# Last expert layer: the down product as three single-pass products in 74 of 128 units

## The edit

Units of blocks 1 and 2 with c < 10 or c > 20, and all units of block 3, are "parted" (21 + 21 + 32 = 74). In them the down product is three products of fp32r operands: high weights with high and low moving rows, low weights with high moving rows. ACT makes the high part of `hidden` (a Copy), DVE the low part (a subtraction), each behind that engine's own work on the following unit. The down weights are split once, in block 0, by ACT (four Copies at c = 21, 23, 25, 27) and POOL (four subtractions). The `hidden` ring goes from 3 to 4, with rings of 3 for the two parts.

```diff
+    PARTED = kind == "gelu"
-    RING, MIDDLE, HIDDEN = SHARE_RING, 3, 3
+    RING, MIDDLE, HIDDEN = SHARE_RING, 3, 4 if PARTED else 3
+    PAIRS = 3
...
+        def parted(n):
+            t, c = divmod(n, N)
+            return PARTED and t > 0 and (t == LAST or c < 10 or c > 20)
...
# POOL
+                if PARTED:
+                    for g in range(len(GROUPS)):
+                        raw, at = down_group(g)
+                        pool.wait_ge(down_cast, g + 1)
+                        pool.tensor_tensor(down_low[:, at, :], raw[:], down_high[:, at, :], ALU.subtract).then_inc(down_split, 1)
...
# PE
-                    pe.matmul(ps_acc[:], down(c), hidden[:, n % HIDDEN, :], start=(c == 0),
-                              stop=(c == N - 1 and kind != "gelu")).then_inc(hid_used, 1)
+                    if parted(n):
+                        if parted_to(n) == 1:
+                            pe.wait_ge(down_split, len(GROUPS))
+                        k = parted_to(n) - 1
+                        pe.wait_ge(hid_split, k + 1)
+                        pe.matmul(ps_acc[:], down_high[:, c, :], hid_high[:, k % PAIRS, :], start=(c == 0), stop=False)
+                        pe.matmul(ps_acc[:], down_high[:, c, :], hid_low[:, k % PAIRS, :], start=False, stop=False)
+                        pe.matmul(ps_acc[:], down_low[:, c, :], hid_high[:, k % PAIRS, :], start=False, stop=False).then_inc(hid_used, 1)
+                    else:
+                        pe.matmul(ps_acc[:], down(c), hidden[:, n % HIDDEN, :], start=(c == 0),
+                                  stop=(c == N - 1 and kind != "gelu")).then_inc(hid_used, 1)
...
# ACT
+                def cast_hidden(n):
+                    if n < 0 or not parted(n):
+                        return
+                    k = parted_to(n) - 1
+                    act.wait_ge(hid_ready, n + 1)
+                    if k >= PAIRS:
+                        before = [i for i in range(n) if parted(i)][k - PAIRS]
+                        act.wait_ge(hid_used, before + 1 + before // N)
+                    nc.scalar.activation(hid_high[:, k % PAIRS, :], hidden[:, n % HIDDEN, :], ACT.Copy).then_inc(hid_cast, 1)
...
                         unit(n)
+                    if PARTED and t == 0 and 21 <= c < 21 + 2 * len(GROUPS) and c % 2:
+                        cast_down((c - 21) // 2)
+                    cast_hidden(n - 1)
                     if t < LAST and c == 4:
                         root(t + 1)
...
+                cast_hidden(UNITS - 1)
                 keep_y(LAST)
...
# DVE
+                def split_hidden(n):
+                    if n < 0 or not parted(n):
+                        return
+                    k = parted_to(n) - 1
+                    dve.wait_ge(hid_cast, k + 1)
+                    dve.tensor_tensor(hid_low[:, k % PAIRS, :], hidden[:, n % HIDDEN, :], hid_high[:, k % PAIRS, :], ALU.subtract).then_inc(hid_split, 1)
...
                     unit(n)
+                    split_hidden(n - 1)
                     if t and c == 4:
                         add_y(t - 1)
```

More of the change, by code:

```diff
@@ L626, in moe @@
         hidden = sb("hidden", [PART, HIDDEN, BLOCK])
+        if PARTED:
+            hid_high, hid_low = (sb(n, [PART, PAIRS, BLOCK], FP32R) for n in ("hidden_high", "hidden_low"))
+            down_high, down_low = (sb(n, [PART, N, DIM], FP32R) for n in ("down_high", "down_low"))
         y = sb("y", [PART, BLOCK])
@@ L645, in moe, with parted_to, down_group @@
         acc_kept, y_turned, x_added = sem("acc_kept"), sem("y_turned"), sem("x_added")
+        if PARTED:
+            down_cast, down_split, hid_cast, hid_split = (sem(n) for n in ("down_cast", "down_split", "hid_cast", "hid_split"))
+        def parted(n):
+            t, c = divmod(n, N)
+            return PARTED and t > 0 and (t == LAST or c < 10 or c > 20)
+        def parted_to(n):
+            return sum(parted(k) for k in range(n + 1))
+        def down_group(g):
+            first, count = GROUPS[g]
+            raw = o.down if g == 0 else rest_down[:, first - FIRST:first - FIRST + count, :]
+            return raw, slice(first, first + count)
         def experts_to(n):
@@ L838, in unit, with cast_down @@
                                              bias=bias_up[:, c:c + 1]).then_inc(act_ready, 1)
+                def cast_down(g):
+                    raw, at = down_group(g)
+                    act.wait_ge(o.down_in if g == 0 else down_in[g], 16)
+                    nc.scalar.activation(down_high[:, at, :], raw[:], ACT.Copy).then_inc(down_cast, 1)
+                def cast_hidden(n):
[7 more added lines that the diff above has]
+                    nc.scalar.activation(hid_high[:, k % PAIRS, :], hidden[:, n % HIDDEN, :], ACT.Copy).then_inc(hid_cast, 1)
                 for n in range(S):
@@ L920, in _ @@
                         o.route(dve, t + 1, c - 13, logits)
+                split_hidden(UNITS - 1)
                 add_y(LAST)
```

## The computation

```python
gate_logits = jnp.einsum('bsd,de->bse', x, Wg) + bg
gate_probs = jax.nn.softmax(gate_logits, axis=-1)
topk_probs, topk_idx = jax.lax.top_k(gate_probs, 2)
topk_probs = topk_probs / jnp.sum(topk_probs, axis=-1, keepdims=True)
weights = jnp.einsum('bske,bsk->bse', jax.nn.one_hot(topk_idx, 8, dtype=x.dtype), topk_probs)
h = jnp.einsum('bsd,edf->bsef', x, W1) + b1      # 8 experts, 128 -> 512
h = jax.nn.gelu(h, approximate=False)
y = jnp.einsum('bsef,efd->bsed', h, W2) + b2     # 512 -> 128
return jnp.einsum('bsed,bse->bsd', y, weights)
```

## Where the time went without the edit

| what | before |
|---|---|
| median of 3 runs (lowest to highest) | 1851.74 us (1850.71 to 1852.6) |
| profiled execution: time, span | 1850.07 us, 1848.3 us |
| mean granted PE clock, share of full speed | 0.956 |
| PE busy over the span | 1670.4 us (90%) |
| last expert layer: Gelus, first and last start | 1629.4 and 1834.4 us |
| Gelu 128x512, ACT, 128 of them, mean | 691 ns |
| multiplication by the share 128x512, DVE, 128 of them, mean | 709 ns |
| split of x, DVE, in one block: high part, low part (each 128x512) | 0.42 and 0.69 us |
| other work of DVE in units 0 to 9 of block 1: statistics, aggregates, variance, add of y, reciprocal, norm | 0.87, 0.38, 0.17, 0.75, 0.17, 1.12 us |
| ACT at the square root of block 1: table load, root, table load | 1.28, 0.20, 1.28 us |
| turned norm copied out by ACT (128x512), block 1 | 0.60 us, ACT idle 5.47 us before it, until PE had turned it |

### One profiled run, no edit

One profiled execution on the slowest core, in us unless ns is written; L12 is line 12 of the kernel. 1 busy time (PEld: TensorE's weight loads), 2 busy tenths in 40 slices (PEclk: granted clock), 3 DMA queues, 4 the chain that ended last, 5 costly groups with the idle time before them and its releaser, 6 DMA issues. The chain is left out here.

```text
span 1848.3 us, 27822 instructions
## 1 busy us (share of the span) xinstructions
PE 1670.4 (90%) x9319; PEld 1280.7 (69%) x9319; DVE 1232.1 (67%) x3493; ACT 844.7 (46%) x2018; POOL 321.2 (17%) x321
## 2 busy tenths in 40 slices
PE   5388895898899997999989999997999999989998
PEld 2266563677566665899966666664999999956564
DVE  6978757667466645378757667665888888855553
ACT  3855654555344444565644323223333333355443
POOL 4776651210100000144431000000000000010000
PEclk9598997899999998999999999998999999999999
DMA  3000000000978891000245646621000100021111
GB/s 111 1 13 1 1 1 17 31 1 4 199 150 152 153 152 42 6 1 8 43 155 123 159 86 124 123 63 42 24 1 2 25 1 1 1 92 41 41 40 40
DMA packets 58294, 104.91 MB, mean 57 GB/s; under 512 B 9375, under 2 KB 13447, under 8 KB 58152
## 3 DMA queue, kind: packets, MB, share of 16 engines
q1 hardware_dynamic: 57048, 101.89, 25.4%
q10 hardware_dynamic: 1104, 1.24, 0.3%
HBM read 100.68 MB, written 2.42 MB: 56 GB/s over the span
## 5 line engine op out<-in xcount | busy, mean ns | idle before, releaser
L767 PE MATMUL L_ffn_ps_acc<-L_ffn_hidden,L_ffn_down 128*128 128x512 f32 x640 | 325.6, 593 | 0.7 <-DVE L_ffn_hidden L904 0.4
L1292 ACT ACTIVATE L_xattn_prob<-L_xattn_ps_s,L_xattn_less 128x154 f32<-128x154 f32 (+1 forms) x384 | 195.4, 518 | 271.7 <-DVE L_xattn_less L1331 271.5
L1258 PE MATMUL L_xattn_ps_o<-L_xattn_values,L_xattn_probT 128*128 128x128 f32 (+1 forms) x1920 | 245.8, 275 | 0.5 <-DVE x_tokens L1379 0.5
L1258 PEld LDWEIGHTS L_xattn_ps_o<-L_xattn_values,L_xattn_probT 128*128 128x128 f32 (+1 forms) x1920 | 229.4, 192 | 0.8 <-issue 0.7
L1331 DVE TENSOR_REDUCE L_xattn_less<-L_xattn_ps_s 128x1 f32<-128x616 f32 (+1 forms) x192 | 153.4, 799 | 88.8 <-PE L_xattn_ps_s L263 86.5
L261 PE MATMUL L_ffn_ps_h<-L_ffn_x_high,L_ffn_up_high 128*128 128x512 f32 x224 | 152.5, 681 | 6.6 <-POOL L_ffn_up_low L695 6.6
L888 DVE TENSOR_TENSOR L_ffn_gated<-L_ffn_middle,L_ffn_ps_h 128x512 f32<-128x512 f32 x132 | 90.6, 686 | 96.5 <-PE L_ffn_ps_h L263 56.6
L904 DVE TENSOR_TENSOR L_ffn_hidden<-L_ffn_middle,L_ffn_share 128x512 f32<-128x512 f32 x128 | 88.7, 709 | 96.7 <-ACT L_ffn_middle L837 80.0
L830 ACT ACTIVATE L_ffn_middle<-L_ffn_ps_h 128x512 f32<-128x512 f32 x132 | 77.8, 598 | 164.1 <-PE L_ffn_ps_h L263 162.1
L261 PE MATMUL L_ffn_ps_h<-L_ffn_x_high_odd,L_ffn_up_high 128*128 128x512 f32 x224 | 152.3, 680 | 0.0
L767 PEld LDWEIGHTS L_ffn_ps_acc<-L_ffn_hidden,L_ffn_down 128*128 128x128 f32 x640 | 118.3, 189 | 31.6 <-issue 4.5
(11 more groups left out here) (557 smaller groups left out, 3615.1 us busy)
## 6 DMA issues: line engine op xcount, KB each, us to landing
L_ffn_share<-L_ffn_shares SPq DMA_DIRECT2D x64, 512.0 KB, 11.0
L_ffn_share_rest<-L_ffn_shares SPq DMA_DIRECT2D x64, 512.0 KB, 16.1
L_ffn_share<-L_ffn_shares SPq DMA_DIRECT2D x32, 256.0 KB, 3.4
L_ffn_up<-L_ffn_ups SPq DMA_DIRECT2D x14, 512.0 KB, 5.8
L_ffn_down<-L_ffn_downs SPq DMA_DIRECT2D x6, 512.0 KB, 10.5
L_ffn_down<-L_ffn_downs SPq DMA_DIRECT2D x8, 256.0 KB, 5.1
l_cos<-dft_cos SPq DMA_DIRECT2D x1, 1024.0 KB, 5.6
l_sin<-dft_sin SPq DMA_DIRECT2D x1, 1024.0 KB, 7.6
```

What stands on the lines that cost most here:

```text
L767: pe.matmul(ps_acc[:], down(c), hidden[:, n % HIDDEN, :], start=(c == 0), stop=(c == N - 1 and kind != "gelu")).then_inc(hid_used, 1)
L1258: mm = pe.matmul(ps_o[:, 0:DIM], probT[0:rows, n % 2, c, :], values[0:rows, base + c, :], start=(G == 1 or u == 0) and c == 0, stop=(G == ...
L1292: ins = nc.scalar.activation(out, scores, ACT.Exp, bias=less[:, n % 2, g:g + 1], accum_out=total[:, n % 2, g:g + 1])
```

## Timing with the edit

The kernel now needs 0.73% more time.

The changed kernel took 1864.8 us (median of 4 runs, 1862.68 to 1868.6) against 1851.6 us for the kernel before in the same comparison: 13.2 us longer, ratio 1.0073 with a 95% interval of 1.006 to 1.0085. The profiled execution took 1864.0 us, its span is 1861.9 us.

The account below looks back on a forecast made before the run. PE was taken to bound the last expert layer, busy 20.00 of 20 us. Blocks 1 and 2 losing about 4 us each and block 3 gaining about 1.4 summed to +6.5, shaded to +5: 1857 us, range 1850 to 1863.

Parts of the forecast that it names:

- The fp32 down product costs 0.87 us, three single passes 0.69, 0.17 us saved a unit: PE's down product in each parted unit: three single passes replace the fp32 one, 12.6 us off PE in 74 units.
- The first down product of a block waits about 1.85 us more, three times: Start of blocks 1 to 3: PE waits for the ps_acc copy, Gelu 1 and unit 0's two parts, about 1.85 us more.
- In units 0 to 9 DVE has more work (16.5 us) than PE (15 us): Blocks 1 and 2, units 0 to 9: new work plus the norm gives DVE 16.5 us where PE took about 15.
- The tenth down product comes about 5 us later: Blocks 1 and 2: statistics, root, add, norm and its copy each hold up PE, about 5 us by the tenth down product.
- Units 21 to 31 gain 1.9 us and lose about as much at the copy of the shares: Late units of blocks 1 and 2: 1.9 us gained, about as much lost at the copy of the shares.
- So blocks 1 and 2 lose about 4 us each: Net of gains and waits in blocks 1 and 2: each about 4 us longer.
- Block 0 costs nothing: Block 0, where the down weights are split: the prediction's sum held no term for it.
- Block 3 gains 1.4 us: Block 3: gains 5.4 us, loses 1.85 at its start, 0.7 at the add, 1.5 in the tail; about 1.4 gained.
- The sum of +6.5: Whole kernel: the block losses and gains summed to 6.5 us slower, then shaded to 5 us slower.
- a comparison of busy time per unit: Each parted unit: new work of 1.30 us on DVE and 1.20 on ACT fits PE's 1.39 alone, not with the norm.

## Review

### Why the prediction was wrong in size

The forecast was 1857 us, 5 us slower, with 1863 us as the upper end; measured were 1864.8 us, 13.2 us slower. The direction and the waits were as argued. Two costs had been put at nothing, PE's half clock and the split of the weights in block 0, and the chains' cost was written down smaller than they gave it.

**The main cause of the outcome.** A unit's high part (ACT) and low part (DVE) stand in strictly ordered lists behind work that waits for PE, so PE runs dry, and part of the time it then runs at half clock: blocks 1 and 2 of the layer took 60.37 and 60.53 us for 53.33 and 53.40. With the same work moved in these lists ahead of the items that wait, the kernel took 4.2 us more than before in place of 13.2; with blocks 1 and 2 left as before and only block 3 parted it took 1.3 us more.

Point by point:

- *The fp32 down product costs 0.87 us, three single passes 0.69, 0.17 us saved a unit.* A unit fell from 1.56 to 1.36 us in block 3, 0.20 us. Slightly better than forecast. The Trainium skill, "FP8 and Floating Point Precision", section "TensorE Precision Notes", has a true fp32 product as four passes through the array; 0.87 us here against 4 x 0.23 = 0.92 us for four single passes come near it.
- *The first down product of a block waits about 1.85 us more, three times.* It started 0.75 us behind the start of the copy of `ps_acc` before and 2.64 us behind it now, in block 1: 1.89 us.
- *In units 0 to 9 DVE has more work (16.5 us) than PE (15 us).* DVE was busy 15.75 us and ACT 16.34 in a stretch of 21.13 us, against 15.67 us before. Load alone explains some 0.7 us; waits explain the rest.
- *The tenth down product comes about 5 us later.* From the start of that copy it took 15.67 us before (1685.62 to 1701.29) and 21.13 us now (1687.10 to 1708.23): 5.46 us.
- *Units 21 to 31 gain 1.9 us and lose about as much at the copy of the shares.* Without the clock this was right: with PE's two longest idle stretches of the block filled with repeated products, and the clock at 1.00, block 1 was 5.45 us behind at the tenth down product and 5.47 us at its end. In the changed kernel the end was 7.04 us behind. PE idled 1.81 us before unit 26, and the passes behind it ran at half clock.
- *So blocks 1 and 2 lose about 4 us each.* This is the step that failed most: 7.04 and 7.13 us. In block 1 the chains gave 5.46 us and had been entered as 4 in spite of the forecast's own 5, and the half clock behind unit 26, for which the forecast had no term, added 1.6 us. Filling the idle stretches, which adds work, made the two blocks 1.57 and 1.70 us shorter, 3.3 us in all, each from one profile; the medians of the two kernels differ by 1.7 us (11.5 and 13.2 us above before) and their intervals overlap.
- *Block 0 costs nothing* (it had no term). It took 66.62 us for 63.44. With the weights split and no unit parted it took 64.76 us, and the kernel 2.5 us more than before. In that run two multiplications of DVE took 2.92 us beside a subtraction of POOL, 1.29 us elsewhere, and PE waited 1.31 us; how much of this belongs to the copies of ACT just ahead is open.
- *Block 3 gains 1.4 us.* It gained 1.99.
- *The sum of +6.5 (its terms give 6.6) was shaded to +5.* The chains followed were nearer than the shading: both terms left out, the clock and block 0, were costs.

On the clock: the trace shows PE busy 0.26 of 2 us, then the 1.2 GHz level (0.50), then 2.4 GHz again. In the Trainium skill, "TensorE: Matmul & The Clock Gate", section "What's actually happening", "the default state is throttled, and activity releases the throttle"; the rows agree in that the clock stays low while PE works again and comes back later. In the changed kernel idle times of 1.78 to 1.81 us were followed by it four times, one of 1.79 us (start of block 3) was not, nor were those of 0.6 to 1.3 us.

### What to carry to other kernels

When work is taken off a saturated engine by giving preparation to two others, write down, for the first unit behind each wait of theirs, the chain from that wait to the saturated engine; a comparison of busy time per unit (here 1.20 and 1.30 us against 1.39) says nothing about it. Prepare the next unit ahead of the waiting item, not behind it, and leave alone the units whose helpers are also held by something long, here a root with two table loads of 1.28 us: with both done, 53 units parted, the kernel took 2.7 us less than before. Once a formerly gapless engine gets idle stretches, give the clock a term of its own, and look for the stretches behind which no further wait takes the lost time up.

### What the runs showed of the hardware that was not expected

- PE's granted clock fell to half in blocks where it had been 1.00 throughout, behind idle times of only 1.8 us; with 1.4 us of repeated products in their place it stayed at 1.00. The length of the idle time alone does not foretell it: with the lists of ACT and DVE reordered 2.06 us were followed by half clock and 2.04 us were not, and with DVE's subtractions cut to 32 of 512 columns one idle time of 1.29 us was.
- DVE is held up beside POOL: DVE's 128x512 fp32 multiplication of two operands in SBUF took 0.69 us alone and up to 2.91 us in the profile of the changed kernel; the longest began together with one of POOL's subtractions, and POOL's 128x1024 subtraction takes 2.4 us. The Trainium skill, "GPSIMD Engine Reference", section "Specifications", has the SBUF interfaces of the two as shared, with contention for DVE instructions with two SBUF inputs; the rows agree.
- The half clock of block 0 begins at different moments. Before, it began at about 1631.6 us, just behind the start of the first down product (1631.23), which took 1.60 us, and ended at about 1635.1; in the changed kernel it began at about 1627.9 us, while PE still waited for that product (start 1629.33, 2.05 us long), and ended at about 1634.7. So it met 5.4 us of PE's work in place of 3.5. In four more kernels the first down product also took 2.05 us; with only the weights split or only block 3 parted it took 1.50 and 1.57, and block 0 was shorter there (64.76 and 65.75 us, 65.84 to 66.83 in the others with split weights). The idle time ahead was much the same in all (4.35 to 4.77 us), and why the clock fell earlier is open.
